# A macaron block on one core: the step loop replaced by one written-out order for each engine

### What does this kernel compute?

```python
# x: (4, 512, 128); E = 8 experts, hidden 512, two experts chosen per token; FFN before and after
x = x + moe(layernorm(x))              # top-2 gates; gelu(x @ W1[e]) @ W2[e]
xn = rms_norm(layernorm(x)) ; proj = xn @ in_proj_w + in_proj_b   # z, x_gate, K, V
x_conv = silu(causal_conv4(x_gate)); gates = x_conv @ gate_w + gate_b   # 7 x 16 per token
# cbar, sbar, beta, vp_scale from gates by softplus, tanh, arctan, exp, sin, cos
Q, K = normalise(x_conv @ Q_w), normalise(K)
def step(S, inp):                      # S: (b, h, 2, 16), one step per token, 512 steps
    Sd = rotate(S, ct, st)             # by cbar, sbar
    Sn = Sd + bt * (vt - Sd @ kt) * kt
    return Sn, Sn
y = (Y @ Q * sigmoid(sel_C)) @ readout_w
y = group_norm(y over all 512 tokens) * silu(z) + D * x_conv
x = x + y @ out_w                      # then the second FFN
```

### What was edited?

All conditions of the step loop and the hardware loop of the second half are gone. On TensorE, ScalarE, VectorE and GpSimd the same jobs are listed one by one in one order over the whole run, and `PLAN` is that order for the two `m_ps` banks. The chain counters no longer restart for each tile, some waits move into the jobs that need them, and ScalarE loads the GELU table when the next chunk needs it instead of right after each special job. Jobs may now stand at any chunk, also of the next FFN tile: `dots_of(-1, 1, 0)`, the last attention job of tile 0, goes between chunks 2 and 3 of FFN tile 2. The recurrence of tile 1 ends among the chunks of the fourth FFN tile, whose last three `down` stand behind it. The arithmetic of each job is unchanged. The first diff lines are shared code; then come GpSimd, ScalarE, TensorE (step, helpers, new order, second half) and VectorE (the same).

```diff
--- before.py
+++ after.py
...
-        STEPS = range(-2, NT + 1)
-
-        def rec_of(s):
-            return 0 <= s < NT
...
-            (0, [("lanes", "lanes")], rec_of),
-            (1, [("rT", "rT")], lambda s: rec_of(s - 1)),
-            (1, [("logits", "logit")], ffn_of),
-            (2, [(f"gr{i}", "gr") for i in range(4)], rec_of),
...
-            (32, [("dots0", "pq")], ahead_of),
-            (34, [("dots1", "pq")], ahead_of)]
...
-        PLAN = [(-3, "turnx", "turnx")] + [(s, nm, e) for s in STEPS for _, part, on in (FULL if s < 2 else BARE) if on(s) for nm, e in part]
+        PLAN = [
+            (-3, "turnx", "turnx"), (-2, "logits", "logit"), (-2, "wT", "wT"), (-2, "b2", "b2"), (-2, "turnx", "turnx"), (-1, "logits", "logit"),
...
-            for s in range(-1, NT - 1):
-                a_scale(s + 1)
-                sums(s + 1)
-                if next_of(s):
-                    x_scale(s + 3)
-                keys(s + 1)
-                scaled(s + 1)
+                pool.wait_ge(wait, m + 1)
+                nc.gpsimd.tensor_tensor(dst[:, :, 0], kn.rearrange("p b (h d) -> p b h d", d=HD),
+                                        by[:].rearrange("p (b h) -> p b h", b=B).unsqueeze(3).broadcast_to([P, B, H, HD]),
+                                        ALU.mult).then_inc(rdy, 1)
+
+            a_scale(0)
+            sums(0)
+            x_scale(2)
+            keys(0)
+            scaled(0, bp, gk, gk_ready, bp_ready)
+            scaled(0, tail, xk, xk_ready, dec_ready)
+            a_scale(1)
+            sums(1)
...
+            def chunk(n, q):
+                if n == 0 and q % HC == 0 and q // HC + 2 < E:
+                    w1_high_part(q // HC + 2)
+                table(GELU)
...
-            def step(s):
-
-                prev, rec, ahead, ffn, nxt, n = rec_of(s - 1), rec_of(s), ahead_of(s), ffn_of(s), next_of(s), s + 2
-                if s >= 2:
-                    bare(s, prev, rec, ahead)
-                    return
-                for q in range(NSLOT):
-                    if q == 0:
-                        if rec:
...
-                    if q == 32:
-                        if ahead:
-                            dots_of(s, 0)
-                    if q == 34:
-                        if ahead:
-                            dots_of(s, 1)
...
+            def warm_scan(s):
+                if s == 2:
+                    pe.wait_ge(gelu_done, HBANKS + NT * E * HC)
+                for k in range(4 if s == NT else NB - 4, NB - 1):
+                    stay_warm(scan_state, NB * (s - 1) + k + 1)
+                stay_warm(starts_ready, 2 * s)
+
+            def chunk(n, q):
+                if q < E * HC:
+                    if q == 0:
+                        pe.wait_ge(x_split, n + 1)
+                    if n == 0:
+                        pe.wait_ge(w1_split, q // HC + 1)
+                    up(n, q)
+                if q >= LAG:
+                    if n == 0 and q == LAG:
+                        pe.wait_ge(ld_w2, 16)
+                    down(n, q - LAG)
+
+            def dots_of(s, i, t):
                 o = job(f"dots{i}", s)
+                if t in WARM_DOTS:
+                    k = 2 * NPAIR * WARM_DOTS.index(t) + 2 * i
+                    stay_warm(bands_begun, k + 1, 2, o)
+                    stay_warm(bands_begun, k + 2, 1, o)
+                pe.wait_ge(bands_ready, NPAIR * t + i + 1)
...
+            for q in range(25, 29):
+                chunk(1, q)
+            dots_of(-1, 0, 0)
+            for q in range(29, 34):
+                chunk(1, q)
+            route(job("logits", 0), 2).then_inc(m_full, 1)
+            chunk(1, 34)
+            chunk(2, 0)
+            lanes_of(0, "gr", gk, gk_ready, 2)
+            chunk(2, 1)
+            lanes(0)
+            chunk(2, 2)
+            dots_of(-1, 1, 0)
+            for q in range(3, 6):
+                chunk(2, q)
+            xnorm(0)
...
+            chunk(3, 31)
+            warm_scan(2)
+            pe.wait_ge(r_ready, 2)
+            nc.tensor.transpose(job("rT", 2)[:, 0:P], rL[:].rearrange("p 4 i -> p (4 i)"), ident).then_inc(m_full, 1)
+            for q in range(32, 35):
+                chunk(3, q)
+            lanes(2)
+            lanes_of(2, "gr", gk, gk_ready, 6)
+            lanes_of(2, "xm", xk, xk_ready, 6)
...
-            def ffn2(b, more):
-
-                n = b + NT
-                pe.wait_ge(x_split, n + 1)
-                for q in range(E * HC + LAG):
-                    if q == LAG:
-                        route(banks2[1], n).then_inc(logits, 1)
-                    if q == LAG + 4:
-                        weights_T(banks2[2], n).then_inc(combT_psum, 1)
-                    if q == LAG + 5:
-                        pe.wait_ge(combT_ready, b + 1)
-                        bias2(banks2[3]).then_inc(b2_psum, 1)
-                    if more and q == GN_AT:
-                        gn_mean(b + 1)
-                    if more and q == GN_AT + 1:
-                        gn_var(b + 1)
-                    if more and q == GN_AT + 8:
-                        out_proj(b + 1)
-                    if more and q == GN_AT + 17:
-                        turn(banks2[0], n + 1).then_inc(xT_psum, 1)
...
+            route(banks2[1], 4).then_inc(logits, 1)
+            for q in range(0, 7):
+                chunk(4, q)
+            weights_T(banks2[2], 4).then_inc(combT_psum, 1)
+            chunk(4, 7)
+            pe.wait_ge(combT_ready, 1)
+            bias2(banks2[3]).then_inc(b2_psum, 1)
+            for q in range(8, 12):
+                chunk(4, q)
+            gn_mean(1)
+            chunk(4, 12)
+            gn_var(1)
+            for q in range(13, 19):
+                chunk(4, q)
+            out_proj(1)
+            for q in range(19, 31):
+                chunk(4, q)
+            turn(banks2[0], 5).then_inc(xT_psum, 1)
...
-            def bare(s, n, m, prev, rec, ahead):
-                if prev:
-                    segment(s - 1, 7)
-                if ahead:
-                    combine(n - 1, 7)
-                    att_head(n - 1)
-                if prev:
-                    att_read(s - 1, 1)
-                    out_turn(s - 1)
-                if ahead:
-                    att_norm(m)
-                if prev:
-                    out_back(s - 1)
-                if rec:
-                    att_band(s)
-                    att_solve(s)
-                    segment(s, 0)
-                    att_back(s)
-                    segment(s, 1)
-                    segment(s, 2)
-                    segment(s, 3)
-                if ahead:
-                    att_norms(m)
-                    att_skip(m)
-                if rec:
-                    att_read(s, 0)
-                if ahead:
-                    att_inverse(m)
-                    att_rates(m)
-                if rec:
-                    segment(s, 4)
-                if ahead:
-                    att_decay(m)
-                    att_turn(m)
...
+            combine(3, 7)
+            att_head(3)
+            out_turn(1)
+            att_back(2)
+            att_band(2)
+            att_norm(3)
+            att_solve(2)
+            segment(2, 0)
+            segment(2, 1)
+            segment(2, 2)
+            out_back(1)
+            segment(2, 3)
+            segment(2, 4)
+            segment(2, 5)
+            segment(2, 6)
+            att_norms(3)
+            att_rates(3)
+            att_decay(3)
+            segment(2, 7)
+            att_skip(3)
+            att_turn(3)
+            att_inverse(3)
+            att_loss(3)
+            att_angle(3)
+            att_read(2, 0)
+            att_bands(3, 0)
+            att_read(2, 1)
+            att_bands(3, 1)
+            att_inputs(3)
+            att_frame(3)
+            out_turn(2)
+            att_back(3)
+            att_band(3)
+            att_solve(3)
+            segment(3, 0)
+            segment(3, 1)
+            segment(3, 2)
+            segment(3, 3)
...
-            def ffn2(b, more):
-
-                n = b + NT
-                dve.wait_ge(logits, b + 1)
-                router_max(n, banks2[1])
-                router(n)
-                dve.wait_ge(b2_psum, b + 1)
-                ffn_acc(n, banks2[3])
-                combine(n, 0)
-                combine(n, 1)
-                if more:
-                    gn_stats(b + 1)
-                combine(n, 2)
-                if more:
-                    gn_affine(b + 1)
-                combine(n, 3)
-                if more:
...
+            ffn_acc(4, banks2[3])
+            combine(4, 0)
+            gn_stats(1)
+            combine(4, 1)
+            gn_affine(1)
+            combine(4, 2)
+            combine(4, 3)
+            out_proj(1)
+            ffn_norm(5)
+            combine(4, 4)
+            combine(4, 5)
+            combine(4, 6)
+            split2(5)
+            dve.wait_ge(logits, 2)
+            router_max(5, banks2[1])
```

(358 more changed lines are left out.)

1026 lines of the change are left out of this document (417 added, 609 removed), and 26 rows, old and new, of the table PLAN.

### Where does the old version spend its time?

The page is one execution under the profiler, slowest core; times in us unless marked ns, Lnnn a source line. Parts: engine busy times, 40 slices in busy tenths (PEclk is TensorE's granted clock), DMA queues, the critical chain, the costliest instruction groups (busy, mean ns, idle before and its releaser), DMA issues.

```text
span 827.2 us, 11614 instructions
## 1 busy us (share of the span) xinstructions
PE 706.7 (85%) x4022; PEld 564.2 (68%) x4022; DVE 465.9 (56%) x1631; ACT 403.3 (49%) x673; POOL 82.6 (10%) x113
## 2 busy tenths in 40 slices
PE   4999999999985799985795266876989989989998
PEld 3999688677873577873544125334879879879897
DVE  3324227776699576599786987874243332332412
ACT  3545559874775365774455224001434533533542
POOL 2255001200010200010200100001000000000000
PEclk9999999999988699987798597797799989999999
DMA  6120100001000000000000001001000200100000
GB/s 198 39 65 2 38 6 9 1 8 32 14 1 1 0 1 27 13 1 0 2 25 14 0 0 39 0 0 39 0 2 1 51 0 0 51 0 0 13 1 14
DMA packets 17759, 14.65 MB, mean 18 GB/s; under 512 B 1384, under 2 KB 14384, under 8 KB 17712
## 3 DMA queue, kind: packets, MB, share of 16 engines
q1 hardware_dynamic: 17712, 14.05, 5.8%
HBM read 9.86 MB, written 4.19 MB: 17 GB/s over the span
## 4 chain that ended last, share of the span: by engine, by line
PE 33%; DVE 17%; issue 2%; ACT 2%; POOL 0%; DVEq 0%; ACTq 0%
PE y_ps L1069 13%; PE h_ps L1024 4%; PE h_ps L1026 4%; PE h_ps L1025 3%; DVE pr L1721 2%; DVE pr L1723 2%; DVE X L1724 2%; DVE cb L1722 1%; PE m_ps L1092 1%; DVE prod L1621 1%; PE m_ps L1393 1%; PE m_ps L1116 1%; DVE qT L1739 1%; DVE rL L1741 1%; PE m_ps L1190 1%
## 5 line engine op out<-in xcount | busy, mean ns | idle before, releaser
L1069 PEld LDWEIGHTS y_ps<-w,hb 128*128 128x128 f32 x2048 | 273.5, 197 | 35.2 <-issue 8.0
L1069 PE MATMUL y_ps<-w,hb 128*128 128x128 f32 x2048 | 277.0, 281 | 4.6 <-ACT hb L615 4.6
L615 ACT ACTIVATE hb<-h_ps,cols 128x512 f32<-128x512 f32 x256 | 172.8, 688 | 192.8 <-PE h_ps L1026 191.5
L1512 DVE SCALAR_TENSOR_TENSOR acc<-y_ps,comb,acc 128x128 f32<-128x128 f32 x240 | 67.5, 344 | 155.3 <-PE y_ps L1069 154.1
L1024 PE MATMUL h_ps<-xh,w1h 128*128 128x512 f32 x256 | 127.9, 500 | 3.5 <-DVE xl L1476 3.5
L1026 PE MATMUL h_ps<-xl,w1h 128*128 128x512 f32 x256 | 104.7, 409 | 0.0
L1025 PE MATMUL h_ps<-xh,w1l 128*128 128x512 f32 x256 | 104.6, 408 | 0.0
L583 ACT ACT_TABLE_LOAD x62 | 79.5, 1283 | 1.9 <-PEq L2034 0.8
L1056 PE MATMUL h_ps<-const 128*128 128x512 f32 x94 | 53.7, 710 | 24.5 <-DVE X L1724 10.4
L1026 PEld LDWEIGHTS h_ps<-xl,w1h 128*128 128x128 f32 x256 | 50.4, 197 | 12.3
L1056 PEld LDWEIGHTS h_ps<-const 128*128 128x128 f32 x94 | 19.1, 223 | 54.4 <-DVE X L1724 23.6
(11 more groups left out here) (300 smaller groups left out, 887.0 us busy)
## 6 DMA issues: line engine op xcount, KB each, us to landing
w1s<-in_w SPq DMA_DIRECT2D x8, 256.0 KB, 3.0
gated<-zt SPq DMA_DIRECT2D x4, 512.0 KB, 3.5
gk<-gated SPq DMA_DIRECT2D x4, 512.0 KB, 4.6
xin<-in_x SPq DMA_DIRECT2D x4, 256.0 KB, 2.9
residual<-rs SPq DMA_DIRECT2D x4, 256.0 KB, 2.3
rs<-residual SPq DMA_DIRECT2D x4, 256.0 KB, 4.8
out_x<-xr SPq DMA_DIRECT2D x4, 256.0 KB, 2.4
win<-in_win SPq DMA_DIRECT2D x1, 400.0 KB, 3.4
```

Of the source, the lines that this page charges most:

```text
L615: nc.scalar.activation(hb[:, q % HBUF, :], hbank(n, q)[:], ACT.Gelu, bias=col("b1", q)).then_inc(gelu_done, 1)
L1069: ins = nc.tensor.matmul(yps[e % YBANKS][:, b * D:(b + 1) * D], hb[:, q % HBUF, b * P:(b + 1) * P], w2[:, e, hc, :], start=(hc == 0 and b ...
L1512: ins = V.scalar_tensor_tensor(dst[:, b, :], yps[e % YBANKS][:, b * D:(b + 1) * D], comb[:, b, e:e + 1], acc[:, b, :], ALU.mult, ALU.add)
```

### How fast was the old version?

| | before |
|---|---|
| time, median of 3 | 828.19 us |
| the profiled execution: its time, its span | 828.95 us, 827.2 us |
| TensorE matmul busy | 706.7 us (85%) |
| VectorE busy | 465.9 us (56%) |
| ScalarE busy | 403.3 us (49%) |
| GpSimd busy | 82.6 us (10%) |
| mean granted TensorE clock | 0.915 |
| ScalarE table loads | 62, 79.5 us |

### What did the forecast say?

TensorE was taken to bound the start, first FFN tiles and second FFN, VectorE the stretch without FFN, neither 187 to 396 us. 11 + 9 + 8 = 28 us; 828.2 - 28 = 800 us, from 786 to 817.

### Faster or slower?

Run time went down by 3.5%.

The changed kernel takes 799.21 us (median of 4 runs, 793.39 to 803.21) against 828.31 us for the kernel before (4 runs, 826.76 to 829.21): ratio 0.9645, 95% interval 0.9584 to 0.9707, faster. The profiled execution is the slowest of the four, 803.21 us, with a span of 801.4 us.

The account below looks back on a forecast made before the run.

Parts of the forecast that it names:

- Second FFN: TensorE-bound second FFN: nearly all of the 9.6 us wait for `gmn_in` goes, plus some 2 us more; 11 us in all.
- the term for the clock: Second FFN, clock 0.94 from 640 to 702 us: fewer stops and no hardware loop give back some 2 us.
- the loss of the hardware loop: Second FFN: having no hardware loop, together with fewer stops, should give back some 2 us.
- No FFN left: VectorE-bound stretch with no FFN left: 12.3 us of VectorE idle time filled, less 3 us of new waits; 9 us.
- a price of 3 us in new waits: Stretch with no FFN left: new waits on ScalarE in tile 3's later chain take perhaps 3 us back.
- reads tile 1 inside the FFN: Stretch with no FFN left: the new order reads tile 1 inside the FFN; no separate size given.
- First FFN beside the attention: 187 to 396 us, neither engine full: jobs sliding across the tile boundary win a quarter of 30.5 us TensorE idle, 8 us.
- The start and the first FFN tiles stay: The start and first FFN tiles, TensorE bound, stay as they are; no gain counted.
- The strongest way to the other side: Fourth FFN tile and tile boundaries: VectorE late, TensorE stops, some 20 us more than is won, 840 us; slower: chance 0.07.

### Why was the prediction right in its sum and wrong in its parts?

The forecast was 800 us (786 to 817); the time is 799.21. That the sum came out is luck: one unforeseen loss of about 20 us hid gains that were under-estimated by about as much. The main cause of the gain, 828.31 to 799.21 us (0.9645), is where a few jobs stand in each engine's order; three such placements were tried by themselves. Statistics of the group norm taken one expert earlier: -15.5 us when put alone into the kernel before (827.98 to 812.5 us). Band products of the next tile slid over the FFN tile boundary: 9.4 us lost when put back (799.21 to 808.62 us). End of tile 1's recurrence pulled into the fourth FFN tile: 6.1 us lost when put back (805.29 us), by intervals that just overlap. Against them stands the pile of warming matmuls, 20.2 us: without them the changed kernel takes 779.05 us. The three make 31.0 us of the 49.3 us between 828.31 and 779.05. The other 18 us no run takes apart; what may be in them is told below, and the table loads on ScalarE, 58 instead of 62 and 5.1 us less, were not tried alone either.

- **Second FFN, forecast -11 us, measured -20.9 us in the trace.** The forecast took off TensorE's waits for the group norm's statistics, and 2 us for a better clock and the loop written out. The waits were right: TensorE stopped three times, 3.20 us each, for `gmn_in`, 9.6 us in all, and the wait is gone. The step that was mis-sized is the term for the clock. TensorE's busy time fell from 234.69 to 224.18 us, 10.5 us, as the clock over the stretch rose from 0.96 to 0.99; about 1.4 us of that is the router of the first tile, which the changed kernel runs ahead of the stretch (1576 and 1566 records). This is what followed a stop in the kernel before; the rows are its timeline of TensorE:

```profile
660.20 0.39 PE L1026 MATMUL h_ps<-xl,w1h 128*128 128x512 f32 x1
660.43 1.05 PE L1069 MATMUL y_ps<-w,hb 128*128 128x128 f32 x8
664.68 0.59 PE L1383 MATMUL m_ps<-gmn_in,const 128*128 128x2 f32 x2 [3.20 <-DVE gmn_in L1937]
665.12 0.77 PE L1024 MATMUL h_ps<-xh,w1h 128*128 128x512 f32 x1
665.70 0.63 PE L1025 MATMUL h_ps<-xh,w1l 128*128 128x512 f32 x1
...
671.68 0.40 PE L1025 MATMUL h_ps<-xh,w1l 128*128 128x512 f32 x1
```

  A matmul of 0.39 us becomes one of 0.63 us behind the stop and stays so for some 6.8 us; the clock is at its lower level, 1.2 GHz, there (0.52 granted from 664.6 to 671.4). Behind the first stop the clock stayed up (1.00 from 604 to 612), behind the third it was low for about half as long (0.83 from 725 to 735). That is about 5 us lost behind the stops (0.48 x 6.8 and 0.17 x 10). Another 3.5 us lies at the start of the second FFN, 0.57 granted in its first 12 us before and 0.86 after. This part is not the new order's: with only the statistics moved, in a job that comes later, the kernel before ran its first 12 us at 1.00. So 9.6 and 5 us are what the placement is worth by the trace, and 15.5 us by the run with nothing else changed. The Trainium skill, "TensorE: Matmul & The Clock Gate", section "HAM oscillation — how this bites in real kernels", describes the same pattern, a wait between bursts of matmuls after which the next burst starts cold; this trace agrees for the second stop and, for half as long, the third, but not for the first, which was of the same length. The forecast also credited the loss of the hardware loop. With the loop kept and the statistics moved, the second half took 229.88 us, against 228.20 in the changed kernel; put the changed kernel's slower start at 0.86 (1.7 us) on top, and the difference is about 3 us, of which 1.4 us is the router. By this estimate the loop is worth 2 us, and at most 3.

- **No FFN left, forecast -9 us, measured +4.3 us.** The forecast was that VectorE's idle time, 6.43 us ahead of the key norms and 5.9 us ahead of two copies of `retT`, would be filled, at a price of 3 us in new waits. Two steps failed. First, up to the end of the last scan the stretch became 17.5 us shorter, but mostly not by filling idle time: VectorE's idle time fell only from 28.7 to 24.8 us (174.75 - 146.05 and 157.27 - 132.43). The waits ahead of the copies of `retT` did go, but the key norms still waited 5.16 us, and 4.00 us of a new wait came in. The rest is work moved away: VectorE's busy time there fell by 13.6 us, two segments of tile 1 and the band products of tile 2, by the counts of their instructions (72 and 64 scan steps, 16 and 8 band products of one form). The forecast saw a part of the move ("reads tile 1 inside the FFN") and gave it no price. The run that put one of the segments and the reads back lost 6.1 us; the other segment and the band products were not tried. Second, the tail behind the scan became 21.8 us longer, and the forecast did not see it: it followed VectorE's order and not TensorE's. To fill VectorE's wait, its copy of `retT` of tile 2 was put behind the seventh segment; TensorE stood at it for 37.01 us; the 28 warming matmuls behind it ran in a block of 24.39 us once it was free; and the transpose that VectorE waited for came 19.77 us late. With the copy moved behind the first segment and the warming kept, the kernel took 782.23 us; with the warming taken out and the copy left late, 779.05 us. Either one ends the loss. TensorE could not let the transpose pass: in the Trainium skill, "TensorE: Matmul & The Clock Gate", section "The mechanism", matmuls start and end in program order, and the trace agrees, with the transpose at 546.97 us behind the block that began at 522.74.

- **First FFN beside the attention, forecast -8 us over 187 to 396 us, measured -12.5 us in FFN tile 2 and 0.0 in tile 3 (160 to 375 us before).** The forecast was that jobs sliding over the tile boundary would win a quarter of TensorE's idle time. The mechanism was right: in the kernel before TensorE waited 6.8 us for band products at the end of tile 2. Its busy time in that tile fell from 99.11 to 92.38 us, in part as the clock was 0.98 instead of 0.92 and in part as matmuls left the tile (568 and 549 records). With the band products put back there, tile 2 took 110.06 us and the whole kernel 9.4 us more. Tile 3 kept its 102.9 us while VectorE did 92.06 us of work in it instead of 71.74. Its gain is not in its own length but in the stretch behind it.

- **"The start and the first FFN tiles stay", measured +5.9 and -2.5 us in the profiled execution.** The step that failed is that nothing moves ahead of FFN tile 1. The router now stands ahead of the first chunk, whose first `up` comes at 15.69 us instead of 12.97, and TensorE waits 2.95 us for the router's weights soon behind it. But most of the 5.9 us is the clock. Four variants with this same start reached tile 1 at 73.95, 74.14, 76.36 and 77.50 us (77.72 in the changed kernel, 71.84 before), and they do so in the order in which their matmuls change from 0.6 to 0.4 us at the start, read from the durations, as the clock column reads 1.00 there. First the changed kernel, then the one without the last scan's warming:

```profile
29.78 0.63 PE L1037 MATMUL h_ps<-xl,w1h 128*128 128x512 f32 x1
32.00 0.39 PE L1036 MATMUL h_ps<-xh,w1l 128*128 128x512 f32 x1
```

```profile
23.05 0.63 PE L1037 MATMUL h_ps<-xl,w1h 128*128 128x512 f32 x1
25.04 0.40 PE L1036 MATMUL h_ps<-xh,w1l 128*128 128x512 f32 x1
```

  With the same program up to there the change comes 7 us earlier in the second, and it is 3.8 us sooner at tile 1. For the new order itself 2 us or less are left (73.95 us against 71.84 before, with the change at 25.0 and 22.8 us). Why the change comes earlier in one execution than in another no run shows.

- **The strongest way to the other side**, TensorE stopping for VectorE at the end of tile 1's recurrence and the kernel at 840 us, did not happen: VectorE was in time there, and putting that end back cost 6.1 us. The figure does not fit its own words either: a loss of 20 us more than is won would be 848 us.

### What carries over to other kernels?

When one engine's order is changed, read what stands behind each wait on the other engines too: work placed to fill a wait, such as warming matmuls hung on another engine's progress, turns into a backlog as soon as an earlier wait outlasts it, and what stands behind it is late (a block of 24.39 us held VectorE for 19.77 us here). A wait on TensorE can cost up to twice its length when the lower clock follows it (of three stops of 3.20 us one was followed by 6.8 us at half the clock, about 3.3 us of lost time, one by half of that, and one by none), so a small job that TensorE asks for should be made one step too early rather than just in time. In a stretch that one engine bounds, count the work that leaves it before counting the idle time that might close. And when one change moves many jobs, a sum that comes out proves little: try the parts one by one.

### What did the runs show of the hardware that was not expected?

- Warming the array through the last scan gained nothing that can be seen: with it, and the copy of `retT` early, 782.23 us; without it, 779.05 us. The tail behind the scan was at nearly the same clock, 0.70 and 0.66, and took 31.48 and 30.83 us.
- Executions of the same instructions differ in when the clock rises. At the start of the kernel the matmuls reached their short duration at 25.0 us in one and at 32.0 us in another; at the start of the second FFN the clock over 12 us was 0.57 in one and 1.00 in another. That moved stretches by 4 to 5 us, as much as some of the edits.
- One call moved by one place in the order of VectorE gave 15.5 us of 828, over half of what the whole rewriting gave (29.1 us).
- A hardware loop of three long bodies on TensorE, ScalarE and VectorE costs some 2 us in 230, and at most 3, against the same bodies written out (an estimate from two executions, clocks taken into account).
